# Layer 0 of a two-layer graph network: VectorE makes the target one-hots of the next even group ahead of the list codes

## The chip, the cores and the metric

The kernel runs on one core of one Trainium2 chip. The metric is the device time of one execution in microseconds (us), the median of several runs. The core has five engines that run in parallel, each with an instruction queue of its own that is worked through in order: TensorE (PE, matrix products; its weight loads are listed as PEld), VectorE (DVE), ScalarE (ACT), GpSimd (POOL, which issues the indirect gathers here) and SyncE (SP, which issues the plain DMA transfers). They meet through semaphores: an instruction waits until a counter has reached a value that another engine's instruction raises.

## The reference

There are 12500 nodes with 64 features, and 212500 edges sorted by target, with 64 features each:

```python
agg = segment_sum(x[src], dst, 12500)                     # layer 0
x = layernorm(x + relu((x + agg) @ W1 + b1) @ W2 + b2)
m = gelu(concat(x[src], edge_attr) @ W_msg + b_msg)       # layer 1
agg = segment_sum(m, dst, 12500)
x = layernorm(x + gelu(((1 + eps) * x + agg) @ W_upd + b_upd))
```

The change concerns layer 0 alone: the gather x[src] and the sum over each node's incoming edges.

## The kernel before

**Tiles, groups, half steps.** 128 edges are a tile, 8 tiles a group, and there are 208 groups. One half step j works on two groups, the even group g = 2j and the odd group g - 1 before it; layer 0 has 104 half steps, written out one behind the other (`half_step0` of each engine). What an engine does in a half step, and in which order, is written by hand, and the queues keep that order.

**Sum of a group.** Since edges are sorted by target, a group's targets lie in a window of 96 nodes. VectorE makes the target one-hots of a group (`make_onehot`, L969: 128 partitions by 8 x 96 comparisons), TensorE multiplies the edges' rows with them (`sum_group`, L1459, 8 products recorded as 16 instructions), and VectorE adds the result to the accumulator (`add_group`, L983). There are two buffers of target one-hots; the one-hots of group g + 2 go where those of g were, so `make_onehot(0, g + 2)` waits for the sum of g, as `add_group(0, g)` does too. TensorE's sum of group g + 1 waits until the one-hots of g + 2 exist.

**Rows by gather.** Even groups (and all of the first 16) get their source rows by indirect DMAs of GpSimd, 8 per group.

**Rows by slots.** Odd groups from 17 on get them otherwise, in slabs of 64 tiles. A hop (`hop`, L1504) is two products of a slot one-hot with a table of all nodes' rows; ScalarE copies each hop's result to the buffer `stage` (L760), and SyncE writes it to memory. For every second hop TensorE spreads the next row numbers (`spread_row_no`, L1486) and VectorE makes the next slot one-hot from them (`slot_onehot`, L1116). The hops of a half step (6 or 7 in most, 4 at the end of a slab) are spread over 8 turns, and each engine's code names the turns 0 to 7 in the places where they come. `pick_rows` (L1547, L1551) then picks the edges' rows out of loaded slots and out of a gathered list; it needs the rank one-hots of VectorE (`rank_onehots`, L1130) and the list one-hots of ScalarE (`list_onehot`, L734 to L743), which ScalarE computes from the same numbers after L1130. ScalarE copies the picked rows (L767), and the odd group's sum waits for that copy.

**Units.** The numbers that all this needs are prepared unit by unit, 16 tiles each. Half steps 0 to 7 prepare a whole unit each. From 8 to 87 a unit takes two half steps: the first (j even) counts ranks, with marks on VectorE (`mark_bins`, L1041), a product (`count_ranks`, L1563) and a reduction on VectorE (`take_ranks`, L1048), four of each per unit; the second (j odd) takes the last count, and then VectorE makes the list codes (`make_codes`, L1078 to L1095, in which L1088 is four comparisons of 128 x 512 that make the unit's list one-hots `in_list`). TensorE multiplies these (`sum_lists`, L1583 and L1587), and VectorE reads the result in `keep_lists` (L1102 to L1108). Half steps 88 to 103 prepare nothing, and from 96 on there are no hops.

**Nodes.** From j = 10 on finished nodes are worked off in between (`center`, `scale0`, `add_bmsg`, `split_y` on VectorE, with products on TensorE).

Of the kernel before, what the change touches and what calls it, by code (L numbers as in the profile page):

```python
# [39 lines left out]
def gnn_kernel(nc, x, src, dst, edge_attr, w1, b1, w2, b2, w_msg, b_msg, w_upd, b_upd, eps, out):  # L40
# [22 lines left out]
    n_groups = iters * SLOTS  # L63
# [82 lines left out]
    def hops_at(j, turn):  # L146

        all_of = hops_of(j)
        turns_of = TURNS - 3 if slab_ends(j) else TURNS
        return all_of[len(all_of) * turn // turns_of:len(all_of) * (turn + 1) // turns_of]  # L150
# [6 lines left out]
    def next_chunk(at):  # L157

        c = at // HOPS + 1
        return c if at % HOPS == 0 and c % hops else None  # L160
# [14 lines left out]
    with ExitStack() as ctx:  # L175
# [267 lines left out]
        def node_turn(step):  # L443

            return (step - LAG, step * STEP - 3, 1) if step >= LAG else None
# [453 lines left out]
        def _(dve):  # L899
# [219 lines left out]
            def slot_onehots(n, j, turn):  # L1119
                for at in hops_at(j, turn):  # L1120
                    if next_chunk(at) is not None:
                        slot_onehot(n, next_chunk(at))

            def rank_onehots(n, hh):
                s, b = L[n], hh % SLOTS
                dve.wait_ge(s.code_spread, hh + 1)
                if hh >= SLOTS:
                    dve.wait_ge(s.picked, hh - SLOTS + 1)
                if n == 0:
                    nc.vector.tensor_scalar(pick[0:BINS, b, 0, :], code_ps[0:BINS, :], part_col[0:BINS, 0:1], None,  # L1130
                                            ALU.is_equal).then_inc(s.rank_pick, 1)
                    return
                nc.vector.tensor_tensor(  # L1133
                    pick[0:BINS, b, 0:RANKS, :],
                    code_ps[0:BINS, :].rearrange("p (a e) -> p a e", a=1).to_broadcast([BINS, RANKS, LIST * P]),
                    part_col[0:BINS, :].rearrange("p (r a) -> p r a", a=1).to_broadcast([BINS, RANKS, LIST * P]),
                    ALU.is_equal).then_inc(s.rank_pick, 1)
# [31 lines left out]
            def scale0(s, j, n):  # L1169
                scale(s, j, n, x1)  # L1170
# [45 lines left out]
            def half_step0(j):  # L1216
                m, g = j - lead, 2 * j
                turn = node_turn(j // 2)
                un, part = prep_unit(j)
                first, second = un is not None and part != 1, un is not None and part != 0  # L1220
                if slab_starts(j) is not None:
                    slot_onehot(0, slab_starts(j))
                if first:
                    mark_bins(un, 0)
                slot_onehots(0, j, 0)
                if j >= 1:
                    add_group(0, g - 1)
                if m >= 0:
                    rank_onehots(0, 2 * m + 1)
                slot_onehots(0, j, 1)  # L1230
                make_onehot(0, g + 1)
                for c in (2 * j, 2 * j + 1):
                    if c < x_chunks:
                        split_x(c)
                if j == flag_at:
                    list_flag()
                if turn and j % 2 == 1:
                    scale0(N[0], turn[0], turn[2])
                slot_onehots(0, j, 2)
                if first:  # L1240
                    take_ranks(un, 0)
                    mark_bins(un, 1)
                elif second:
                    take_ranks(un, 3)
                    find_over(un)
                slot_onehots(0, j, 3)
                add_group(0, g)
                if 0 <= m + 1 < n_e:
                    rank_onehots(0, 2 * m + 2)
                slot_onehots(0, j, 4)  # L1250
                if first:
                    take_ranks(un, 1)
                    mark_bins(un, 2)
                elif second:
                    make_codes(un)
                if j == flag_at:
                    merge_flags()
                slot_onehots(0, j, 5)
                if g + 2 < n_groups:
                    make_onehot(0, g + 2)  # L1260
                if turn and j % 2 == 0:
                    center(N[0], turn[0], turn[2])
                for k in (6, 7):
                    slot_onehots(0, j, k)
                if first:
                    take_ranks(un, 2)
                    mark_bins(un, 3)
                    if second:
                        take_ranks(un, 3)
                        find_over(un)  # L1270
                        make_codes(un)
                        keep_lists(un)
                elif second:
                    keep_lists(un)
                if turn and j % 2 == 1:
                    add_bmsg(N[0], turn[0], turn[2])
                    split_y(N[0], turn[0], turn[2])
# [5 lines left out]
            for j in range(halves):  # L1283
                half_step0(j)
# [560 lines left out]
```

## Time and profile before

| | before |
|---|---|
| median of 3 runs | 3044.65 us (3041.39 to 3050.74) |
| the profiled execution's own time | 3040.15 us |
| its span in the trace | 3038.3 us |
| mean granted TensorE clock | 0.867 of full speed |
| stage of layer 0 with slots and units | about 250 to 1400 us |
| layer 1 | from about 1550 us on |

The profile is one execution, recorded by the hardware. Busy time is the time in which an engine worked on an instruction. The granted clock is the share of TensorE's full speed that the chip allowed; 0.50 is 1.2 GHz and 1.00 is 2.4 GHz. In a timeline each row is an instruction, or several of one line in a row, with its start, its duration, and in brackets how long the engine had been idle before and what ended that. A table of waits adds up such idle times by who waited for whom. Durations overlap a little on VectorE and ScalarE, since the next instruction starts while the last is still being written, so the time that an instruction takes on its queue is best read from start to start.

### The profile page before, as it was taken

To read this page: it belongs to the slowest core of one execution; us is meant where nothing else is said; L and a number is where in the kernel's file an instruction comes from. 1 tells how busy PE (TensorE), PEld (TensorE's weight loads), DVE (VectorE), ACT (ScalarE), POOL (GpSimd) and SP (SyncE) were. 2 spreads that over 40 slices of the span, in tenths; PEclk is the share of its full clock that TensorE was granted. 3 is DMA by queue.
4 is the path that set the end of the run, shared out by engine and by line. 5 is a ranking of instruction groups with operands and counts; after the bars stand their busy time and mean duration, and the time that the engine had idled before them with its cause. 6 is when DMAs were issued, how large, how long until landed. Compare 5 with 4: busy or idle time off the path is not lost.

```text
span 3038.3 us, 84502 instructions
## 1 busy us (share of the span) xinstructions
PE 2294.3 (76%) x31810; PEld 2067.1 (68%) x31810; DVE 2070.8 (68%) x4538; ACT 1722.9 (57%) x3309; POOL 2100.5 (69%) x2188
## 2 busy tenths in 40 slices
PE   3256777878788777877724688888888888888886
PEld 2145777777777777766614578787777787787776
DVE  6566888888889888875412466666666666666654
ACT  1024666666666666666501366666666666666664
POOL 4557777777777777777637766677677666776675
PEclk6567899888888888888856799999999999999998
DMA  3224555545555554555332466676677677676763
GB/s 104 91 71 101 127 128 129 131 123 134 125 131 130 127 129 125 134 128 129 75 101 58 123 153 159 156 171 159 160 164 172 154 164 161 160 165 153 165 151 82
DMA packets 714681, 402.72 MB, mean 133 GB/s; under 512 B 573425, under 2 KB 678589, under 8 KB 714030
## 3 DMA queue, kind: packets, MB, share of 16 engines
q1 hardware_dynamic: 644648, 319.56, 41.1%
q0 software_dynamic: 69632, 77.73, 13.6%
q8 instruction: 262, 4.29, 0.6%
q14 instruction: 139, 1.14, 0.1%
HBM read 263.09 MB, written 133.99 MB: 131 GB/s over the span
## 4 chain that ended last, share of the span: by engine, by line
PE 42%; DVE 22%; ACT 12%; issue 12%; POOL 7%; DMA 4%; DVEq 1%; SPq 0%; ACTq 0%; POOLq 0%
PE psum L1459 19%; POOL rows L652 7%; PE psum L1724 6%; DVE pick L1133 4%; PE psum L1504 4%; ACT stage L760 3%; ACT away L736 3%; DVE pick L1130 3%; DVE in_list L1088 3%; PE psum L1547 3%; DMA shared<-in_edge_attr 2%; PE psum L1525 2%; DVE onehot L969 2%; DVE slot_pick L1116 2%; PE psum L1486 2%
## 5 line engine op out<-in xcount | busy, mean ns | idle before, releaser
L652 POOL DMA_INDIRECT rows<-in_x,src_idx x896 | 888.9, 992 | 343.2 <-issue 266.0
L652 POOL DMA_INDIRECT rows<-msg_table,src_idx x896 | 845.7, 944 | 327.1 <-issue 273.7
L760 ACT CAST stage<-psum 128x384 bf16<-128x384 f32 x1200 | 536.2, 477 | 625.7 <-PE psum L1504 622.5
L1504 PE MATMUL psum<-table,slot_pick 125*128 125x192 bf16 x2400 | 412.3, 255 | 291.3 <-ACT stage L760 209.2
L1116 DVE TENSOR_SCALAR slot_pick<-psum,part_col 125x512 bf16<-125x512 f32 x600 | 446.7, 745 | 98.4 <-PE psum L1486 93.4
L983 DVE TENSOR_TENSOR acc<-acc,psum 64x48 f32 x832 | 165.0, 198 | 476.8 <-PE psum L1459 461.6
L1547 PE MATMUL psum<-slots,pick 100*128 100x64 bf16 x9216 | 478.6, 195 | 3.7 <-issue 2.3
L1547 PEld LDWEIGHTS psum<-slots,pick 100*128 100x128 bf16 x9216 | 426.1, 99 | 9.8 <-issue 4.4
L736 ACT ACTIVATE away<-psum,part 128x512 f32<-128x512 f32 x384 | 262.5, 684 | 284.8 <-DVE pick L1133 283.5
L1504 PEld LDWEIGHTS psum<-table,slot_pick 125*128 125x128 bf16 x2400 | 180.9, 101 | 348.6 <-DVE slot_pick L1116 163.2
L969 DVE TENSOR_TENSOR onehot<-psum,dst_loc 128x768 f32<-128x768 f32 x416 | 394.8, 949 | 3.0 <-issue 1.0
L1551 PE MATMUL psum<-list_rows,pick 128*128 128x64 bf16 x4608 | 395.6, 194 | 0.0
L1459 PE MATMUL psum<-onehot,shared 128*64 128x96 f32 x3322 | 375.2, 275 | 9.3 <-issue 8.5
L1459 PEld LDWEIGHTS psum<-onehot,shared 128*64 128x64 f32 x3322 | 334.4, 157 | 43.3 <-issue 32.8
L1724 PE MATMUL psum<-wedge_diag,shared 128*128 128x128 f32 x1664 | 260.4, 306 | 74.8 <-ACT shared L830 70.0
L1724 PEld LDWEIGHTS psum<-wedge_diag,shared 128*128 128x128 f32 x1664 | 226.3, 211 | 92.3 <-ACT shared L830 86.7
L667 POOL DMA_INDIRECT list_rows<-msg_parts,list_idx x192 | 181.1, 943 | 152.5 <-PE psum L1551 110.3
L743 ACT ACTIVATE pick<-away,iota_n 128x512 bf16<-128x512 f32 x384 | 274.2, 714 | 6.3
L1303 DVE TENSOR_TENSOR shared<-psum,rows 128x512 f32<-128x512 f32 x112 | 77.5, 692 | 254.2 <-PE psum L1724 140.3
L1486 PE MATMUL psum<-slot_row,ident_b 100*128 100x128 bf16 x2400 | 244.1, 226 | 7.6 <-DVE slot_row L1108 7.6
L1551 PEld LDWEIGHTS psum<-list_rows,pick 128*128 128x128 bf16 x4608 | 248.6, 99 | 0.0
L667 POOL DMA_INDIRECT list_rows<-x_parts,list_idx x192 | 182.3, 949 | 93.7 <-issue 49.8
(148 smaller groups left out, 3915.2 us busy)
## 6 DMA issues: line engine op xcount, KB each, us to landing
slot_rows<-stage SPq DMA_DIRECT2D x600, 192.0 KB
slots<-slot_rows SPq DMA_DIRECT2D x192, 600.0 KB
shared<-in_edge_attr SPq DMA_DIRECT2D x207, 256.0 KB
rows<-in_x,src_idx POOLq DMA_INDIRECT x896
rows<-msg_table,src_idx POOLq DMA_INDIRECT x896
x_parts<-table SPq DMA_DIRECT2D x1, 4687.5 KB
table<-msg_parts SPq DMA_DIRECT2D x1, 4687.5 KB
msg_parts<-shared SPq DMA_DIRECT2D x47, 96.0 KB
```

The source lines that it names most:

```text
L652: pool.indirect_dma_start(out=rows[:, h, k * d:(k + 1) * d], out_offset=None, in_=from_table, in_offset=bass.IndirectOffsetOnAxis(ap=src_i ...
L667: pool.indirect_dma_start(out=list_rows[:, e, k, :], out_offset=None, in_=from_parts, in_offset=bass.IndirectOffsetOnAxis(ap=list_idx[:, 2 ...
L736: nc.scalar.activation(away[:, :], code_ps, ACT.Abs, bias=part_1[:, 0:1]).then_inc(s.list_away, 1)
L760: nc.scalar.copy(stage[:, b, part * hop_f:(part + 1) * hop_f], hop_ps[n][at % 2]).then_inc(s.staged, 1)
L969: nc.vector.tensor_tensor(onehot[:, h, :, :], iota_ps.rearrange("p (a n) -> p a n", a=1).to_broadcast([P, GROUP, WINDOW]), dst_loc[:, g * ...
L1116: nc.vector.tensor_scalar(slot_pick[:, b, :], row_no_ps[0:ROWS, :], part_col[0:ROWS, 0:1], None, ALU.is_equal).then_inc(s.slot_pick, 1)
L1459: last = nc.tensor.matmul(sums_ps, of_tile(k), onehot[:, g % SLOTS, k, :], start=k == 0, stop=k == k_last)
L1486: last = nc.tensor.matmul(row_no_ps[:, i * SLOT:(i + 1) * SLOT], ident_b[0:BINS, b:b + 1].to_broadcast([BINS, P]), slot_row[:, k, :], star ...
L1504: last = nc.tensor.matmul(hop_ps[n][at % 2][:, i * d3:(i + 1) * d3], slot_pick[:, chunk % SLOTS, c * SLOT:(c + 1) * SLOT], table[:, chunk ...
L1547: nc.tensor.matmul(to, pick[0:BINS, b, r, edges], slots[:, e, t * RANKS + r, k * d:(k + 1) * d], start=fresh and i == r == k == 0, stop=Fa ...
L1551: last = nc.tensor.matmul(to, pick[:, b, RANKS, edges], list_rows[:, e, hh % 2, k * d:(k + 1) * d], start=False, stop=k == PARTS - 1, skip ...
L1724: last = nc.tensor.matmul(to[:, k * P:(k + 1) * P], eat[:, h, k * P:(k + 1) * P], wedge_diag[:, :], start=alone_in_bank or k == 0, stop=al ...
```

## The change

In `half_step0` of VectorE the call of `make_onehot(0, g + 2)` moves from behind the slot one-hots of turn 5 to directly behind `add_group(0, g)` and the rank one-hots:

```diff
                 add_group(0, g)
                 if 0 <= m + 1 < n_e:
                     rank_onehots(0, 2 * m + 2)
+                if g + 2 < n_groups:
+                    make_onehot(0, g + 2)
                 slot_onehots(0, j, 4)
                 if first:
                     take_ranks(un, 1)
                     mark_bins(un, 2)
                 elif second:
                     make_codes(un)
                 if j == flag_at:
                     merge_flags()
                 slot_onehots(0, j, 5)
-                if g + 2 < n_groups:
-                    make_onehot(0, g + 2)
                 if turn and j % 2 == 0:
                     center(N[0], turn[0], turn[2])
```

The call, its operands and its waits stay the same, and so do the queues of the other engines. On VectorE's queue, in a second half step with 6 hops (j mod 8 = 1 or 5; L1130 are the rank one-hots, L969 the target one-hots, L1078 to L1095 the list codes, L1116 a slot one-hot, L1102 the first read of `keep_lists`), the two pieces of the difference are, the first ahead of the list codes:

```order
 L983 TENSOR_TENSOR acc<-acc,psum 64x48
 L1130 TENSOR_SCALAR pick<-psum,part_col 100x512
+L969 TENSOR_TENSOR onehot<-psum,dst_loc 128x768
 L1078 SCALAR_TENSOR_TENSOR code<-psum,code 128x16
 L1080 SCALAR_TENSOR_TENSOR list_at<-psum,over 128x16
```

and the second behind them:

```order
 L1088 TENSOR_TENSOR in_list<-iota_n,list_at 128x512 x4
 L1095 SCALAR_TENSOR_TENSOR codes<-code 128x16
-L1116 TENSOR_SCALAR slot_pick<-psum,part_col 125x512
-L969 TENSOR_TENSOR onehot<-psum,dst_loc 128x768
-L1116 TENSOR_SCALAR slot_pick<-psum,part_col 125x512
+L1116 TENSOR_SCALAR slot_pick<-psum,part_col 125x512 x2
 L1102 COPY code<-psum 128x4
 L1104 SCALAR_TENSOR_TENSOR list_idx<-psum,code 128x4
```

The target one-hots, which stood between two slot one-hots behind the list codes, now stand ahead of the codes. On the same queue in a first half step (j mod 8 = 2 or 6; L1048 and L1041 are a count's reduction and a mark, L1147 begins the node work):

```order
 L983 TENSOR_TENSOR acc<-acc,psum 64x48
 L1130 TENSOR_SCALAR pick<-psum,part_col 100x512
-L1116 TENSOR_SCALAR slot_pick<-psum,part_col 125x512
-L1048 TENSOR_REDUCE ranks<-psum 128x4
-L1041 TENSOR_TENSOR in_bin<-iota_n,row_bin 128x400
-L969 TENSOR_TENSOR onehot<-psum,dst_loc 128x768
+L969 TENSOR_TENSOR onehot<-psum,dst_loc 128x768
+L1116 TENSOR_SCALAR slot_pick<-psum,part_col 125x512
+L1048 TENSOR_REDUCE ranks<-psum 128x4
+L1041 TENSOR_TENSOR in_bin<-iota_n,row_bin 128x400
 L1147 TENSOR_TENSOR v<-psum,nodes 128x128
 L1152 TENSOR_REDUCE total<-v 128x2
```

Here a slot one-hot, a reduction and a mark now stand behind the target one-hots.

## Rows read from the trace of the kernel before

**Rows 1.** The page, part 1: busy us, share of span, instructions of each engine.
```profile
PE 2294.3 (76%) x31810; PEld 2067.1 (68%) x31810; DVE 2070.8 (68%) x4538; ACT 1722.9 (57%) x3309; POOL 2100.5 (69%) x2188
```

**Rows 2.** Stage 250 to 1400 us: length, busy of PE, PEld, DVE, ACT, POOL; clock, DMA, GB/s.
```profile
250.00:1400.00 1150.00, 909.93 (x13727) 821.96 (x13727) 981.64 (x2485) 753.89 (x1528) 848.39 (x875) 0.88 0.52 128
```

**Rows 3.** Waits, 300 to 1400 us: who for whom, us in total, times, longest.
```profile
PE psum L1504 <- ACT stage L760: 91.1, 61, 2.3
...
PE psum L1504 <- DVE slot_pick L1116: 55.7, 29, 3.0
...
POOL list_rows L667 <- PE psum L1551: 43.9, 29, 3.3
...
PE psum L1583 <- DVE in_list L1088: 23.6, 10, 2.5
DVE code L1102 <- PE psum L1587: 22.0, 39, 1.1
```

**Rows 4.** Timeline, VectorE, pattern A: start, us, line, operation [idle before <- releaser].
```profile
607.01 2.49 DVE L1088 TENSOR_TENSOR in_list<-iota_n,list_at 128x512 bf16<-128x512 f32 x4
...
609.55 0.74 DVE L1116 TENSOR_SCALAR slot_pick<-psum,part_col 125x512 bf16<-125x512 f32 x1
610.21 0.94 DVE L969 TENSOR_TENSOR onehot<-psum,dst_loc 128x768 f32<-128x768 f32 x1
611.07 0.74 DVE L1116 TENSOR_SCALAR slot_pick<-psum,part_col 125x512 bf16<-125x512 f32 x1
612.07 0.16 DVE L1102 COPY code<-psum 128x4 f32<-128x4 f32 x1 [0.26 <-PE psum L1587]
```

**Rows 5.** Timeline, TensorE, pattern A, early and at the stretch's end.
```profile
610.34 0.34 PE L1504 MATMUL psum<-table,slot_pick 125*128 125x192 bf16 x2 [2.81 <-DVE slot_pick L1116]
...
611.96 2.82 PE L1459 MATMUL psum<-onehot,picked 128*64 128x96 f32 x16
...
1296.98 0.34 PE L1504 MATMUL psum<-table,slot_pick 125*128 125x192 bf16 x2 [2.81 <-DVE slot_pick L1116]
```

**Rows 6.** Timeline, VectorE, pattern C.
```profile
583.15 0.94 DVE L969 TENSOR_TENSOR onehot<-psum,dst_loc 128x768 f32<-128x768 f32 x1
584.54 0.16 DVE L1102 COPY code<-psum 128x4 f32<-128x4 f32 x1 [0.44 <-PE psum L1587]
```

**Rows 7.** Timeline, TensorE, pattern C.
```profile
583.20 0.55 PE L1583 MATMUL psum<-row_bin,in_list 128*128 128x2 bf16 x16 [2.38 <-DVE in_list L1088]
```

**Rows 8.** Timeline, VectorE, pattern B.
```profile
635.36 0.95 DVE L969 TENSOR_TENSOR onehot<-psum,dst_loc 128x768 f32<-128x768 f32 x1
```

**Rows 9.** Timeline, TensorE, pattern B.
```profile
635.48 0.34 PE L1504 MATMUL psum<-table,slot_pick 125*128 125x192 bf16 x2 [2.08 <-ACT stage L760]
635.65 0.56 PE L1583 MATMUL psum<-row_bin,in_list 128*128 128x2 bf16 x16
```

**Rows 10.** Timeline, VectorE, a first half step.
```profile
620.34 0.74 DVE L1116 TENSOR_SCALAR slot_pick<-psum,part_col 125x512 bf16<-125x512 f32 x1
...
621.96 0.95 DVE L969 TENSOR_TENSOR onehot<-psum,dst_loc 128x768 f32<-128x768 f32 x1
```

**Rows 11.** Timeline, TensorE, two first half steps (623.50 and 650.23).
```profile
623.50 0.34 PE L1504 MATMUL psum<-table,slot_pick 125*128 125x192 bf16 x2 [1.06 <-ACT stage L760]
624.36 1.53 PE L1459 MATMUL psum<-onehot,picked 128*64 128x96 f32 x16 [0.53 <-ACT picked L767]
...
650.23 0.33 PE L1504 MATMUL psum<-table,slot_pick 125*128 125x192 bf16 x2 [1.81 <-ACT stage L760]
```

**Rows 12.** Waits, 45 to 260 us.
```profile
PE psum L1459 <- DVE onehot L969: 2.4, 2, 1.2
```

**Rows 13.** Timeline, VectorE, one of the first eight half steps.
```profile
97.77 0.57 DVE L1048 TENSOR_REDUCE ranks<-psum 128x4 f32<-128x400 f32 x1 [0.28 <-PE psum L1563]
...
101.39 0.57 DVE L1048 TENSOR_REDUCE ranks<-psum 128x4 f32<-128x400 f32 x1 [0.61 <-PE psum L1563]
```

**Rows 14.** Stage view of 612 to 615 us, columns as in rows 2.
```profile
612.00:615.00 3.00, 3.00 (x20) 2.77 (x20) 2.45 (x11) 0.00 (x0) 2.39 (x3) 0.50 0.36 74
```

## The prediction

> **What bounds the kernel now.** I read the page's busy shares first. No engine is full: TensorE 76%, GpSimd 69%, VectorE 68% [rows 1]. The change touches layer 0 alone, so I cut out that stage. From 250 to 1400 us VectorE is busy 981.64 of 1150 us, 85%, TensorE 909.93, GpSimd 848.39, and the mean granted clock is 0.88 [rows 2]. VectorE is the fullest, but full is not the same as bound, so the third view is who waits for whom in 300 to 1400 us [rows 3]. TensorE waits in three places: its slot-row products (L1504) for ScalarE's stage copy, 91.1 us in 61 waits; the same products for VectorE's slot one-hots (L1116), 55.7 us in 29; the list products (L1583) for VectorE's list one-hots (L1088), 23.6 us in 10. VectorE waits for the slot-row numbers at L1102 39 times, 22.0 us. So the engines hand the work back and forth, and what decides is which hand-over is last in each half step. The fourth view, the timelines, tells that. GpSimd waits 43.9 us for TensorE's list picks [rows 3], and no row there has TensorE waiting for gathered rows, so the gathers follow the loop and give it nothing to hide a delay in.
>
> Half steps j = 8 to 87 prepare one unit of tiles every two half steps. I call the even one the "first" and the odd one the "second"; there are 40 of each.
>
> **The step that moves.** `make_onehot(0, g + 2)` is one instruction of VectorE (L969). Its cost on the queue is from its start to the next start: 610.21 to 611.07, 0.86 us [rows 4]. Nothing is added or removed, so the sum of VectorE's work stays. What passes behind it are the slot one-hots of turns 4 and 5, the counts and marks of a first half step, and `make_codes` of a second. The consumer of the moved one-hot is the sum of the next odd group, in the next half step. No row of 300 to 1400 us shows a wait of that sum for the one-hot; in 45 to 260 us there are 2, 2.4 us together [rows 12]. So being earlier is worth at most 2.4 us, and I take 0: those two are the one-hot of group g + 1, which does not move.
>
> **Second half steps, where the cost lies.** There are three patterns, by the number of hops.
>
> Pattern A (j mod 8 = 1 and 5, 20 half steps). VectorE makes the list one-hots from 607.01, then a slot one-hot at 609.55, then the target one-hots at 610.21, then another slot one-hot at 611.07 [rows 4]. TensorE has sat idle for 2.81 us until the first of these slot one-hots and goes on at 610.34; behind it come the list products, the slot-row numbers, and the next sum L1459 at 611.96 [rows 5]. VectorE resumes at 612.07, released by L1587 [rows 4]. Before, the target one-hots lay wholly beside TensorE's products. Afterwards they stand ahead of `make_codes`, TensorE starts 0.86 us later, and so does L1587, for which VectorE then waits. The wait is the same at the end of the stretch: 2.81 us in front of the product at 1296.98 [rows 5]. Cost 20 x 0.86 = 17.2 us.
>
> Pattern C (j mod 8 = 7, 10 half steps). TensorE waits 2.38 us for the list one-hots themselves and starts at 583.20 [rows 7], while VectorE is in the target one-hots from 583.15 and then still waits 0.44 us at L1102 [rows 6]. The cover is gone again: 10 x 0.86 = 8.6 us, and the wait at L1102 should grow from 0.44 to 1.3 us.
>
> Pattern B (j mod 8 = 3, 10 half steps). Here ScalarE's stage copy is last: the hop starts at 635.48, the list products at 635.65 [rows 9]. The target one-hots start at 635.36, so the list one-hots are done just before [rows 8]. Done 0.86 us later they are ready at about 636.25, and the list products slip by 0.6 us; another cycle of the same pattern gives 0.5. I take 0.55: 5.5 us.
>
> Is a delay of the second half step won back? The next work of both engines hangs on L1587: TensorE's sum, VectorE's add and rank one-hots, and through these ScalarE's copies. The delay is handed on whole. Together 31.3 us.
>
> **First half steps, at nothing.** With j mod 8 = 2 and 6 the slot one-hot of turn 4 (620.34) [rows 10] now starts 0.86 us later, and the hop that needs it too. But the last hop waits 1.06 us for ScalarE's stage copy and starts at 623.50 [rows 11]. ScalarE's work hangs on the rank one-hots, which stay in front of the moved instruction. So 0.86 of the 1.06 us are used up, and 0.2 us is left. With j mod 8 = 0 and 4 the same hop waits 1.81 us [rows 11], and the slot one-hot needed for it slips by 0.86: hidden. If that cover were gone, it would cost 40 x 0.86 = 34 us more. Half steps 88 to 95 have no unit and the same ScalarE wait, 96 to 103 have nothing between the two places: 0.
>
> **The first eight half steps.** There the moved instruction stood between a mark and the following count. Without it VectorE must wait for TensorE's count, as it does for 0.61 us where nothing lies between [rows 13]; it gains the 0.28 us that it now waits ahead of the earlier count [rows 13]. Net 0.33 us in the four half steps without hops, 1.3 us. In the four with hops the price lies between 0.33 and the whole 0.86; I take 0.45, near the lower end because part of the later waits are there already. That is 1.8 us. Together 3.1 us, at worst 4 x 0.33 + 4 x 0.86 = 4.8.
>
> **TensorE's clock.** After the 2.81 us of idle time the granted clock falls from full to 0.50 (1.2 instead of 2.4 GHz) for 612 to 615 us [rows 14], and L1459 takes 2.82 us instead of the 1.53 us of the fast groups [rows 5, 11]. An idle stretch longer by 0.86 us can make this wider. Lower bound 0, since the sum behind it is at the low clock already; upper bound, one more fast group of sums turned slow in every third of 40 half steps, 13 x (2.82 - 1.53) = 17 us. I take 3 us, near the lower end, because the idle stretches that I see are already followed by a low stretch.
> The Trainium skill, "TensorE: Matmul & The Clock Gate", section "Why this matters for your kernels", asks that idle gaps between bursts be kept short, since a long one throws the clock back to the low level. The trace agrees in kind: 2.81 us of idle and then 0.50.
>
> **Sum.** 17.2 + 8.6 + 5.5 + 3.1 + 3 = 37.4 us. The profiled execution took 3040.15 us, so it would take 3077.5. The median of the three timed runs is 3044.65, 4.5 us above; with the same difference the median after is 3044.65 + 37.4 = 3082 us, 1.2% more.
>
> **Rivals.**
> (a) The clock charges more. The longer idle stretches cost 10 to 25 us instead of 3: 3089 to 3104. For it: the sums of first half steps run at full clock (1.53 us [rows 11]) and would lose by it. Against: the sums right behind the long idle stretch are slow already. Chance 0.14.
> (b) Only part arrives. If the delays of B and some of A are taken up in a wait for ScalarE that I have not seen, 10 to 22 us remain: 3055 to 3067. For it: 91.1 us of TensorE's waits are for ScalarE [rows 3]. Against: these follow VectorE's rank one-hots and move along. Chance 0.11.
> (c) No change. VectorE does the same work, at 85% the fullest engine; if that alone set the time, an exchange of order would cost nothing: 3040 to 3053. Against: TensorE's idle 2.81 us ends exactly behind the instructions that are pushed back. Chance 0.06.
> The Trainium skill's rule, "Perfetto Trace Analysis", section "Identifying the Most-Contended Engine", takes the engine of highest occupancy as the bottleneck, and by it the result would be (c). The waits in the trace speak against it here.
> (d) Faster. The next odd sum (L1459) really waits for the target one-hots in places that the trace puts down to ScalarE's copy (`picked`), 0.53 us in a first half step [rows 11]. An earlier one-hot would remove up to 40 x 0.53 = 21 us. It decides if the one-hot ends later than that copy, and if then the delays of the second half steps (31 us) are hidden too. In that case 3023 to 3040. Against: in the trace the one-hot starts at 621.96 and lasts 0.95 us [rows 10], and the sum starts only at 624.36 [rows 11], 1.45 us after it. Chance 0.03.
> (e) The main forecast, 3068 to 3096: 0.66.
> That the change doesn't do what it says I exclude: in the order of VectorE's queue the instruction stands where the diff puts it, and no other queue differs.
>
> **Numbers.** The likeliest is 3082. Range: (e), and the nearer halves of (a) and (b), 3062 to 3098. A measurement of this kernel can tell about 0.3% (9 us) from no change, so slower means above 3054: (a), (b), (e), 0.91; within 0.3%, 0.06; faster 0.03.
>
> **What would show it.** Right: the stretch of layer 0 grows by 31 to 37 us, layer 1 does not; the idle time before the hop of pattern A goes from 2.81 to 3.67 us, before L1583 in C from 2.4 to 3.2; the wait at L1102 grows by about 0.8 us in B and C; the last hop of a first half step still starts released by ScalarE. Wrong: if TensorE's wait in A stays 2.8 us, if the first half steps grow too (then the sum lacks up to 34 us), or if the mean granted clock of 250 to 1400 us falls by 0.02 or more, which is rival (a).

## The result and the profile after

| | before | after |
|---|---|---|
| median of 6 runs | 3043.02 us (3026.90 to 3050.74) | 3080.99 us (3065.48 to 3090.07) |
| ratio, 95% interval | | 1.0139 (1.0116 to 1.0162) |
| the profiled execution's own time | 3040.15 us | 3090.07 us |
| span in the trace | 3038.3 us | 3088.2 us |
| mean granted TensorE clock | 0.867 | 0.860 |

The change makes the kernel 1.4% slower, 38 us by the medians and 42 us (35 to 49) by the ratio; the forecast was 3082 us. The profiled execution after is the longest of its six, 9 us over their median, so the two traces differ by 50 us in all, more than the medians do. I come back to that.

Every engine has as many instructions as before. VectorE's busy time grew by 3.5 us, but TensorE's by 21 us, by the page of the kernel after, part 1 (compare [rows 1]):

```profile
PE 2315.3 (75%) x31810; PEld 2084.4 (67%) x31810; DVE 2074.3 (67%) x4538; ACT 1723.8 (56%) x3309; POOL 2101.5 (68%) x2188
```

To compare the same work, I take the stretch from `keep_lists` of the last one-step unit to that of the last unit (from a start of L1102 to another, 40 units, half steps 8 to 87). The stage view of it, with the columns of [rows 2], before:

```profile
259.31:1324.96 1065.65, 849.99 (x12833) 768.28 (x12833) 926.15 (x2352) 699.31 (x1416) 784.61 (x808) 0.88 0.52 127
```

and after:

```profile
260.64:1360.68 1100.04, 860.10 (x12833) 775.09 (x12833) 929.33 (x2352) 700.51 (x1416) 784.15 (x808) 0.87 0.50 123
```

The counts of instructions are the same on every engine, and the stretch is 34.4 us longer. Before it the first eight half steps are 1.3 us longer. These 36 us are the cost in layer 0. VectorE computes the first result of layer 1 at 1788.4 us before and at 1825.1 after, 36.7 us later.

That 34.4 us are 0.86 us per unit is a coincidence, since two of the 40 units are not like the others. The first (half steps 8 and 9) contains TensorE's waits for gathered rows, and it took 35.58 us before and 34.15 after. The unit of half steps 80 and 81 took 30.79 us in the trace before, 28.80 after, and 27.3 to 29.1 us in the traces of all experiments. The other 38 units, from one start of L1102 to the next, grew by 37.8 us together, 0.99 us each.

Who waits in that stretch, by the groups of TensorE's instructions (line, shapes, count | busy us, mean ns | idle before and its releasers), before:

```profile
L1504 PE MATMUL psum<-table,slot_pick 125*128 125x192 bf16 x1000 | 175.2, 258 | 138.2 <-ACT stage L760 79.0 <-DVE slot_pick L1116 58.5
...
L1459 PE MATMUL psum<-onehot,rows 128*64 128x96 f32 x1296 | 127.3, 253 | 8.0 <-DMA rows<-in_x,src_idx 7.3 <-issue 0.5
...
L1587 PE MATMUL psum<-rank_row,in_bin 128*100 128x2 bf16 x640 | 47.6, 204 | 0.0
...
L1583 PE MATMUL psum<-row_bin,in_list 128*128 128x2 bf16 x640 | 22.3, 164 | 23.6 <-DVE in_list L1088 23.6
```

and after:

```profile
L1504 PE MATMUL psum<-table,slot_pick 125*128 125x192 bf16 x1000 | 176.5, 260 | 138.3 <-DVE slot_pick L1116 92.9 <-ACT stage L760 45.0
...
L1459 PE MATMUL psum<-onehot,rows 128*64 128x96 f32 x1296 | 126.8, 252 | 3.4 <-DMA rows<-in_x,src_idx 3.2 <-issue 0.2
...
L1587 PE MATMUL psum<-rank_row,in_bin 128*100 128x2 bf16 x640 | 59.9, 223 | 0.0
...
L1563 PE MATMUL psum<-in_bin,rank_b 128*128 128x400 bf16 x160 | 54.0, 337 | 14.6 <-DVE in_bin L1041 14.6
...
L1583 PE MATMUL psum<-row_bin,in_list 128*128 128x2 bf16 x640 | 23.8, 167 | 36.2 <-DVE in_list L1088 36.2
```

The hops' idle time is the same in sum, 138 us, but 34 us of it have gone over from ScalarE's name to VectorE's. The equal sum hides two opposite things. In pattern A the waits for the slot one-hot grew from 56.2 to 73.9 us, which is a real cost. In the first half steps ScalarE's share fell by about 34 us, and VectorE's rose by 16.7 us at the hops and by 14.6 us at the count products (L1563). The timelines show both.

**Pattern A after** (the half step of [rows 4, 5], here 11.7 us later). TensorE:

```profile
622.00 0.50 PE L1504 MATMUL psum<-table,slot_pick 125*128 125x192 bf16 x2 [3.71 <-DVE slot_pick L1116]
...
622.72 0.61 PE L1583 MATMUL psum<-row_bin,in_list 128*128 128x2 bf16 x16
623.19 1.52 PE L1587 MATMUL psum<-rank_row,in_bin 128*100 128x2 bf16 x16
624.64 2.82 PE L1459 MATMUL psum<-onehot,picked 128*64 128x96 f32 x16
```

and VectorE:

```profile
617.30 0.95 DVE L969 TENSOR_TENSOR onehot<-psum,dst_loc 128x768 f32<-128x768 f32 x1
...
618.62 2.57 DVE L1088 TENSOR_TENSOR in_list<-iota_n,list_at 128x512 bf16<-128x512 f32 x4
...
621.20 0.74 DVE L1116 TENSOR_SCALAR slot_pick<-psum,part_col 125x512 bf16<-125x512 f32 x1
...
624.75 0.16 DVE L1102 COPY code<-psum 128x4 f32<-128x4 f32 x1 [1.04 <-PE psum L1587]
```

The target one-hots stand ahead of the codes, the wait is 3.71 us where it was 2.81 [rows 5], and now VectorE idles 1.04 us at L1102 where it idled 0.26 [rows 4]. The products behind the wait are slower too: L1587 takes 1.52 us.

**Patterns C and B after.** TensorE in C (594.04) and B (648.20):

```profile
594.04 0.59 PE L1583 MATMUL psum<-row_bin,in_list 128*128 128x2 bf16 x16 [3.20 <-DVE in_list L1088]
...
648.20 0.34 PE L1504 MATMUL psum<-table,slot_pick 125*128 125x192 bf16 x2 [2.09 <-ACT stage L760]
648.94 0.59 PE L1583 MATMUL psum<-row_bin,in_list 128*128 128x2 bf16 x16 [0.41 <-DVE in_list L1088]
```

C waits 3.20 us for 2.38 [rows 7]. B has the old wait for ScalarE and a new one of 0.41 us behind it, where the list products followed at once [rows 9].

**First half steps after**, TensorE, j mod 8 = 2 or 6 (634.71 to 637.08) and 0 or 4 (661.99, 663.28):

```profile
634.71 0.34 PE L1504 MATMUL psum<-table,slot_pick 125*128 125x192 bf16 x2 [0.80 <-DVE slot_pick L1116]
...
636.21 0.34 PE L1504 MATMUL psum<-table,slot_pick 125*128 125x192 bf16 x2 [0.20 <-ACT stage L760]
637.08 1.53 PE L1459 MATMUL psum<-onehot,picked 128*64 128x96 f32 x16 [0.52 <-ACT picked L767]
...
661.99 0.34 PE L1563 MATMUL psum<-in_bin,rank_b 128*128 128x400 bf16 x1 [0.71 <-DVE in_bin L1041]
663.28 0.33 PE L1504 MATMUL psum<-table,slot_pick 125*128 125x192 bf16 x2 [0.95 <-ACT stage L760]
```

TensorE waits for VectorE for 0.80 us and then only 0.20 us for ScalarE, where it had waited 1.06 us for ScalarE [rows 11]. The end is still ScalarE's. So in the first half steps about 31 us of idle time have changed names, from ScalarE to VectorE, without making them longer.

### The profile page after: what moved, and what is told of

Same layout as the page of the kernel before. It is cut to its first block, busy times and chain, and to the rows that moved or that the text cites. A ratio compares the mean times of both kernels' runs of the same rounds, so it can differ in the third digit from the quotient of the medians.

```text
span 3088.2 us, 84502 instructions
## 1 busy us (share of the span) xinstructions
PE 2315.3 (75%) x31810; PEld 2084.4 (67%) x31810; DVE 2074.3 (67%) x4538; ACT 1723.8 (56%) x3309; POOL 2101.5 (68%) x2188
## 4 chain that ended last, share of the span: by engine, by line
PE 41%; DVE 25%; issue 11%; ACT 10%; POOL 5%; DMA 5%; DVEq 1%; SPq 1%; ACTq 0%; POOLq 0%
PE psum L1459 19%; PE psum L1724 5%; POOL rows L652 5%; DVE pick L1133 5%; DVE onehot L969 4%; DVE in_list L1088 3%; PE psum L1504 3%; ACT stage L760 3%; ACT away L736 3%; DVE pick L1130 3%; DMA shared<-in_edge_attr 3%; PE psum L1547 2%; DVE slot_pick L1116 2%; PE psum L1525 2%; PE psum L1587 2%
## 5 line engine op out<-in xcount | busy, mean ns | idle before, releaser
L1116 DVE TENSOR_SCALAR slot_pick<-psum,part_col 125x512 bf16<-125x512 f32 x600 | 446.7, 744 | 108.9 <-PE psum L1486 107.0
L1547 PE MATMUL psum<-slots,pick 100*128 100x64 bf16 x9216 | 473.3, 194 | 3.2 <-issue 3.2
L1547 PEld LDWEIGHTS psum<-slots,pick 100*128 100x128 bf16 x9216 | 422.1, 99 | 8.5 <-issue 3.6
L969 DVE TENSOR_TENSOR onehot<-psum,dst_loc 128x768 f32<-128x768 f32 x416 | 394.7, 949 | 3.2 <-issue 1.0
L1459 PE MATMUL psum<-onehot,shared 128*64 128x96 f32 x3322 | 382.4, 278 | 10.7 <-issue 10.0
L1459 PEld LDWEIGHTS psum<-onehot,shared 128*64 128x64 f32 x3322 | 340.6, 159 | 44.7 <-issue 34.5
```

Of the source, the lines that this page charges most:

```text
L969: nc.vector.tensor_tensor(onehot[:, h, :, :], iota_ps.rearrange("p (a n) -> p a n", a=1).to_broadcast([P, GROUP, WINDOW]), dst_loc[:, g * ...
L1116: nc.vector.tensor_scalar(slot_pick[:, b, :], row_no_ps[0:ROWS, :], part_col[0:ROWS, 0:1], None, ALU.is_equal).then_inc(s.slot_pick, 1)
L1459: last = nc.tensor.matmul(sums_ps, of_tile(k), onehot[:, g % SLOTS, k, :], start=k == 0, stop=k == k_last)
L1547: nc.tensor.matmul(to, pick[0:BINS, b, r, edges], slots[:, e, t * RANKS + r, k * d:(k + 1) * d], start=fresh and i == r == k == 0, stop=Fa ...
```

## The experiments

Each was timed against the kernel before on the same chip; the ratio is to that, with its 95% interval. "Stretch" is the stretch of 40 units in its trace, between the same two starts of L1102's instruction; it is 1065.65 us before. "38 units" is how much the steady units of it took more than before. Single traces differ there by some 4 us: moving the one-hots in the first eight half steps changes nothing in these units, and they still took 4.1 us more. In the copied rows of an experiment the line numbers are its own, some lines on from the ones used so far.

| kernel | ratio | stretch, us | 38 units, us |
|---|---|---|---|
| the change | 1.0139 (1.0116 to 1.0162) | 1100.0 | +37.8 |
| in second half steps only | 1.0134 (1.0110 to 1.0158) | 1104.1 | +41.3 |
| in first half steps only | 1.0016 (1.0000 to 1.0032) | 1064.1 | +0.5 |
| in the first eight only | 1.0004 (0.9986 to 1.0021) | 1065.1 | +4.1 |
| in pattern A only | 1.0084 (1.0060 to 1.0109) | 1088.1 | +25.4 |
| in patterns B and C only | 1.0075 (1.0053 to 1.0098) | 1082.2 | +21.8 |
| behind the codes | 1.0100 (1.0076 to 1.0124) | 1089.9 | +24.0 |
| spare comparison ahead of the codes | 1.0135 (1.0102 to 1.0167) | 1102.2 | +39.6 |
| spare comparison behind them | 1.0035 (1.0018 to 1.0053) | 1071.7 | +12.0 |
| slot one-hot ahead of the codes | 0.9938 (0.9915 to 0.9961) | 1045.1 | -14.0 |
| slot-row products first | 0.9887 (0.9864 to 0.9911) | 1033.4 | -30.0 |
| both of these | 0.9877 (0.9857 to 0.9897) | 1031.0 | -29.9 |
| the change on slot-row products first | 0.9955 (0.9939 to 0.9970) | 1051.8 | -11.2 |

### Which half steps pay

The first three split the change by half steps. Their edit is one condition:

```diff
                     rank_onehots(0, 2 * m + 2)
+                early = j >= lead and j % 2 == 1
+                if early and g + 2 < n_groups:
+                    make_onehot(0, g + 2)
                 slot_onehots(0, j, 4)
...
                 slot_onehots(0, j, 5)
-                if g + 2 < n_groups:
+                if not early and g + 2 < n_groups:
                     make_onehot(0, g + 2)
```

with `j % 2 == 0` for the first half steps and `j < lead` for the first eight.

**Second half steps only.**

> The target one-hots move ahead only in the 40 second half steps (j odd, 9 to 87, and the odd ones behind them); the first half steps and the first eight keep the old order. Theory (the list codes of second half steps are what the engines wait for): nearly the whole loss is here, +31 to +35 us over the kernel before, in the trace pattern A waits 3.67 us, pattern C 3.2 us. Rival 1 (the loss comes from first half steps or from VectorE's work in general): under +12 us. Rival 2 (the first eight half steps carry part): +25 us or less.

Measured +1.34%, 41 us (33 to 48): the whole loss, and somewhat above the 31 to 35 us expected, as the 41.3 us of the 38 units are. Both rivals fall. In the trace pattern A waits 73.8 us in 20 half steps, 3.69 us each.

**First half steps only.**

> The target one-hots move ahead only in the first half steps (j even, from 8 on). Theory: ScalarE's stage copy covers it, 0 (-5 to +5 us); TensorE's last hop of a first half step then waits 0.2 us (pattern j mod 8 = 2, 6) and about 0.95 us (0, 4) for ScalarE instead of 1.06 and 1.81, with the rest of the wait put down to VectorE. Rival 1 (first half steps lose too): +17 to +34 us.

Measured +0.16%, 0 to 10 us, and the stretch is 1.6 us shorter in the trace. The rival of 17 to 34 us falls. Its timeline of TensorE shows the cover used up to 0.20 us, as in the trace after:

```profile
622.55 0.34 PE L1507 MATMUL psum<-table,slot_pick 125*128 125x192 bf16 x2 [1.10 <-DVE slot_pick L1116]
...
624.06 0.34 PE L1507 MATMUL psum<-table,slot_pick 125*128 125x192 bf16 x2 [0.20 <-ACT stage L760]
```

**The first eight only.**

> The target one-hots move ahead in the first eight half steps alone. The time can't show it (below 0.3%): 0 to +5 us. The trace can: in its half steps 0 to 3 the reduction waits 0.6 us for TensorE's count where it waited 0, and the 0.28 us ahead of the earlier count are gone; the first unit of the two-step kind then starts 1 to 3 us later. Rival: no shift, because the gathers set the pace of these half steps.

Measured 1.0004, no difference that can be told by the time. The timeline of VectorE in one of them (compare [rows 13]) has two waits of 0.61 us for the count and no longer the 0.28 us:

```profile
98.00 0.96 DVE L969 TENSOR_TENSOR onehot<-psum,dst_loc 128x768 f32<-128x768 f32 x1
...
100.53 0.57 DVE L1048 TENSOR_REDUCE ranks<-psum 128x4 f32<-128x400 f32 x1 [0.61 <-PE psum L1566]
...
102.20 0.57 DVE L1048 TENSOR_REDUCE ranks<-psum 128x4 f32<-128x400 f32 x1 [0.61 <-PE psum L1566]
```

The stretch of the units begins at 263.45 us; in nine traces with the old order there it begins at 258.3 to 260.2, in the change's own at 260.64. Against the middle of those nine the cost is 1.4 us by the one trace and 4.2 by the other, around the 3.1 us of the sum, and no sharper. The expectation had 1 to 3 us. Its rival may be right in part: the first unit behind, in which TensorE waits for gathered rows, took 33.10 us where it took 35.58, which would give more than half of the delay back; but that unit varies from 31.95 to 37.50 us between the traces, so this is not shown.

### Which instruction of a second half step is waited for

**Pattern A only** (`early = j >= lead and j % 4 == 1`).

> The target one-hots move ahead only in half steps with j mod 4 = 1 (pattern A, 20 with list codes). Theory: 20 x 0.86 = +17 us, 14 to 21. Rival (the losses of the patterns don't add up, because what one delays another takes up, or because TensorE's clock follows the whole period): clearly off 17, near 0 or near 34.

Measured +0.84% or 25 us (18 to 33), more than the 17.2 us of the sum; the stretch grew by 22.5 us.

**Patterns B and C only** (`j % 4 == 3`).

> The target one-hots move ahead only in half steps with j mod 4 = 3 (patterns B and C, 10 each with list codes). Theory: 8.6 + 5.5 = +14 us, 10 to 18. Rival as for pattern A alone: near 0 or near 34. The two together should give what moving them in all second half steps gives.

Measured +0.75% or 23 us (16 to 30), again more than the sum; the stretch grew by 16.5 us. The two ratios add to 1.0159, and together the patterns gave 1.0134; the intervals don't tell the one from the other. So the patterns add up roughly, and neither alone gives nothing or everything. The 38 units (+25.4 and +21.8 us) agree with the times, but not with the waits alone: TensorE's busy time in the stretch also grew, for the same 12833 products, by 7.0 us in the one and by 6.6 in the other.

**Behind the codes.**

```diff
+                late = not (j >= lead and j % 2 == 1)
+                if not late and g + 2 < n_groups:
+                    make_onehot(0, g + 2)
                 slot_onehots(0, j, 5)
-                if g + 2 < n_groups:
+                if late and g + 2 < n_groups:
                     make_onehot(0, g + 2)
```

> From the kernel before, the target one-hots go between the list codes and the slot one-hot of turn 5 in second half steps. Only pattern A has such a slot one-hot, so B and C keep their order. Theory (in A TensorE waits for the slot one-hot, in B and C for the list one-hots): the same as moving them in pattern A alone, +16 to +25 us. Rival (what counts in all patterns is when the list one-hots are done): 0, -5 to +5 us.

Measured +1.00% or 30 us (23 to 38), above the 16 to 25 us expected, though the interval reaches into them; the stretch is 24.2 us longer, as with pattern A alone (22.5). The rival falls: the list one-hots are done as early as before, and the loss of pattern A is there in full. What TensorE waits for in A is the slot one-hot, in C the list one-hots (and in B these too, once they are late). Its groups of TensorE show both, in the columns used above; 75.8 us for slot one-hots where it was 58.5, and the 23.8 us for the list one-hots unchanged:

```profile
L1507 PE MATMUL psum<-table,slot_pick 125*128 125x192 bf16 x1000 | 176.1, 259 | 154.6 <-ACT stage L760 78.4 <-DVE slot_pick L1116 75.8
...
L1586 PE MATMUL psum<-row_bin,in_list 128*128 128x2 bf16 x640 | 22.9, 165 | 23.8 <-DVE in_list L1088 23.8
```

### The same work in two places

Both add one comparison of 128 x 768 to VectorE in each second half step and move nothing. Its result is read by nobody.

```diff
+        spare = shared[:, 5 * GF:5 * GF + GROUP * WINDOW].rearrange("p (a n) -> p a n", n=WINDOW)
...
+            def spare_onehot(g):
+                nc.vector.tensor_tensor(
+                    spare,
+                    iota_n[:, 0:WINDOW].rearrange("p (a n) -> p a n", a=1).to_broadcast([P, GROUP, WINDOW]),
+                    dst_loc[:, g * GROUP:(g + 1) * GROUP].rearrange("p (g a) -> p g a", a=1)
+                    .to_broadcast([P, GROUP, WINDOW]), ALU.is_equal)
...
                     rank_onehots(0, 2 * m + 2)
+                if j >= lead and j % 2 == 1:
+                    spare_onehot(g)
```

and, for the other, the last two lines behind `make_onehot(0, g + 2)` in its old place.

**Ahead of the codes.**

> From the kernel before, with all of its order kept, a spare comparison of the same size (128 x 768, into an unused part of shared; nothing reads it) is added on VectorE directly ahead of the list codes in the second half steps. Theory (only the place counts): as much as the change, +30 to +42 us, though the target one-hots keep their old place. Rival (the loss comes from where the one-hots are missing, behind the codes, or from the earlier one-hots themselves): under +20 us.

**Behind the target one-hots.**

> The same spare comparison, but directly behind the target one-hots in the second half steps. Theory: VectorE waits there for TensorE's list products (0.26 to 0.9 us per unit at L1102) and again ahead of the add (0.2 to 0.7 us), so most of the 0.86 us is hidden: 0 to +12 us. Rival (VectorE is the bound, 85% busy, and each microsecond of its work costs one): +31 us or more, as ahead of the codes.

Measured +1.35% (41 us, 31 to 51) ahead and +0.35% (11 us, 5 to 16) behind; the stretch grew by 36.5 and by 6.0 us, its 38 steady units by 39.6 and by 12.0, for the same 34.6 us of VectorE's time (40 x 0.86 or 0.87). In the timeline of the first, VectorE, the spare comparison takes the place that the change gives to the target one-hots, while these stand where they did:

```profile
617.57 0.95 DVE L977 TENSOR_TENSOR shared<-iota_n,dst_loc 128x768 f32<-128x768 f32 x1
...
622.09 0.94 DVE L970 TENSOR_TENSOR onehot<-psum,dst_loc 128x768 f32<-128x768 f32 x1
```

In the second, VectorE's wait in front of `keep_lists` pays for most of it. It was 0.26 us in front of 612.07 [rows 4], and it is gone:

```profile
611.57 0.94 DVE L977 TENSOR_TENSOR shared<-iota_n,dst_loc 128x768 f32<-128x768 f32 x1
612.43 0.74 DVE L1124 TENSOR_SCALAR slot_pick<-psum,part_col 125x512 bf16<-125x512 f32 x1
613.25 0.16 DVE L1110 COPY code<-psum 128x4 f32<-128x4 f32 x1
```

Over the whole trace these waits fell from 38.8 us in 48 places to 16.8 in 12. So 22.0 of the 34.6 us were hidden in them, and the other 12.6 are about what the kernel lost.

The loss of the change needs nothing but 0.86 us of work ahead of the codes. It is no property of the target one-hots, and VectorE's 85% busy share does not make each microsecond of its work cost one.

### The other way round

**Slot one-hot ahead of the codes.**

```diff
                 elif second:
+                    slot_onehots(0, j, 5)
                     make_codes(un)
                 if j == flag_at:
                     merge_flags()
-                slot_onehots(0, j, 5)
+                if first or not second:
+                    slot_onehots(0, j, 5)
```

> From the kernel before, the other way round: in second half steps the slot one-hot of turn 5 goes ahead of the list codes. Its input is there before VectorE begins the codes. Theory: pattern A (20 half steps) no longer waits 2.81 us for the slot one-hot; the hop and the slot-row numbers move into the wait, ScalarE's stage copy (about 609.7 in the row of 610.34) becomes last for the hop, and the list products start about 0.2 to 0.6 us earlier, since the list one-hots are now 0.66 us later: -4 to -12 us. Rival (the codes are what all hangs on): +5 to +13 us.

Measured 0.62% faster, 19 us (12 to 26); the stretch is 20.6 us shorter, of which 14.0 lie in the 38 steady units. Right in its sign, and too low in size: the forecast was 4 to 12 us, and only the lowest end of the interval touches it. TensorE's busy time fell by 6.7 us, which the expectation had left out. In TensorE's groups the wait for slot one-hots has fallen from 58.5 to 1.8 us, and ScalarE's copy is last instead:

```profile
L1506 PE MATMUL psum<-table,slot_pick 125*128 125x192 bf16 x1000 | 174.7, 258 | 127.4 <-ACT stage L760 124.9 <-DVE slot_pick L1116 1.8
```

**Slot-row products first.** TensorE's L1587 needs only the marks and ranks that VectorE finished before the codes; it need not stand behind the list products. `code_step` says that VectorE has read the sums in the same bank.

```diff
+            def sum_slot_rows(un):
+                pe.wait_ge(code_step, 5 * un + 2)
+                for t in range(UNIT):
+                    nc.tensor.matmul(slot_row_ps[:, t * RANKS:(t + 1) * RANKS], in_bin[:, t, :],
+                                     rank_row[:, t, :], start=False, stop=True, skip_group_check=True)
...
-                                     row_bin[:, tile, :], start=t == 0, stop=t % LIST == LIST - 1,
+                                            row_bin[:, tile, :], start=False, stop=t % LIST == LIST - 1,
...
+                if second and not first:
+                    sum_slot_rows(un)
                 do_hops(0, j, 7)
```

In `sum_lists` the slot-row products are dropped; in the first eight half steps `sum_slot_rows` follows `sum_over`.

> From the kernel before, VectorE's order kept. TensorE multiplies the slot-row products (L1587, 16 products, 0.89 to 1.52 us), which need only what VectorE has made before the list one-hots, while it waits for these, ahead of the last hop. Behind the list one-hots there remain the list products alone. Theory (this stretch of the second half steps is the path in every unit): pattern A about 0.8 us, C 0.5 us (the slot-row read of the first half step behind it is then last), B 1.2 us earlier, since the target one-hots are then last for the next sum; in all -25 to -40 us. Rival (the stretch is not the path but its waits are): 0 to -10 us.

Measured 1.13% faster, 34 us (27 to 41). The rival falls. Not all of it lies in the second half steps: in the trace the stretch is 32.2 us shorter, and it also begins 10.4 us earlier, because the products go ahead in the first eight half steps too. (The traced execution is the fastest of its six, 15 us below their median, so the trace shows more than the time.) By pattern, from one sum behind the list products to the next in the 38 units, A gained 8.6 us, B 9.9 and C 10.8, where the theory gives about 14, 12 and 5. So the mechanism is there, but that its total fits is in part luck. TensorE's timeline in pattern A, with one row of VectorE: the products (L1582 here) lie in the old wait, and the sum starts 0.9 us after the hop, not 1.62 us [rows 5], and takes 1.51 us:

```profile
587.56 0.88 PE L1582 MATMUL psum<-rank_row,in_bin 128*100 128x2 bf16 x16
...
590.34 0.94 DVE L969 TENSOR_TENSOR onehot<-psum,dst_loc 128x768 f32<-128x768 f32 x1
...
590.47 0.34 PE L1504 MATMUL psum<-table,slot_pick 125*128 125x192 bf16 x2 [2.03 <-DVE slot_pick L1116]
590.65 0.39 PE L1486 MATMUL psum<-slot_row,ident_b 100*128 100x128 bf16 x4
590.87 0.54 PE L1589 MATMUL psum<-row_bin,in_list 128*128 128x2 bf16 x16
591.38 1.51 PE L1459 MATMUL psum<-onehot,picked 128*64 128x96 f32 x16
```

**Both.**

> The slot one-hot of turn 5 ahead of the list codes, and the slot-row products ahead of the last hop, together. Theory: in pattern A the target one-hots then end last (602.2 in the trace of the slot one-hot alone, where the sum starts at 602.52), so the two gains add up only in part: -35 to -50 us against the kernel before. Rival (they take the same time away): not more than the better of the two alone.

Measured 0.9877, 37 us faster. That lies in the range of the theory, but also at the rival's value: the stretch is 2.5 us shorter than with the slot-row products alone, the 38 units are level, the ratios can't be told apart, and the 20.6 us of the slot one-hot do not come on top. So the rival describes it better. It is the fastest kernel of the study by its median (3000.09 us), level with the one before it. In both VectorE no longer waits at L1102's instruction at all (0.0 us in the trace), which fits with VectorE being last there. TensorE also waits longer for gathered rows, 19.1 us with the slot-row products first and 18.0 with both, where it was 7.3 before; that can be another reason why the gains don't add up. Neither was tested by itself.

**The change on slot-row products first.**

> The change under study, on the kernel with the slot-row products first. Theory: with less of TensorE's work behind the codes, the late place of the target one-hots is itself partly on the path, so moving them ahead costs less than 0.86 us: A 0.8, C 0.4, B 0.3 us, together about +23 us (18 to 30) over that kernel, against +38 on the kernel before. Rival (a fixed price of the place): +34 to +40 us.

Against the kernel that it was made on, the ratio is 0.9955 to 0.9887, 0.7% or about 21 us (from the two medians: 20), and the stretches differ by 18.4 us. The theory said 23, the rival 34 to 40. The price of the early place depends on what stands behind it. The row of 590.34 above shows how: there the sum starts at 591.38, right behind the end of the target one-hots (591.28), so their late place had become part of the path, as the theory says.

## Why the prediction was right

**Pattern A, 17.2 us.** The waits for the slot one-hot in 20 half steps went from 56.2 to 73.9 us, +17.7 us. The step holds.

**Pattern C, 8.6 us.** A wait of 2.38 us became one of 3.20; over the ten half steps the waits went from 23.6 to 32.1 us, +8.5 us. The step holds.

**Pattern B, 5.5 us.** The new wait is 0.41 us, not 0.55: 4.1 us. Mis-sized by 1.4 us, since ScalarE covers a little more. The three together are 30.3 us by the waits, where the sum had 31.3.

**First half steps, 0.** The covers were used as the sum said, to 0.20 us where I said 0.2, and 0.95 where 1.81 less 0.86 is 0.95. Moving there alone gave 0 to 10 us, so nothing is excluded below 10 us by the timing, but the stretch did not grow.

**First eight half steps, 3.1 us.** 1 to 4 us by the traces. Not settled more closely.

**TensorE's clock, 3 us.** This is the term that was too small. Of the 34.4 us of the stretch, 24.3 are more idle time of TensorE and 10.1 are more busy time, 849.99 to 860.10 us, for the same 12833 products. In the two runs that move nothing in second half steps the busy time is 1.4 and 2.3 us above that of before, so 10.1 is hardly chance, though the split is rough, since the profile models the ends of products. L1587 itself became slower, 59.9 us busy for 47.6, +12.3 us for the same 640 products; other groups became faster, the picks L1547 most (204.5 to 196.8). The error did not show in the total because the three waits (30.3 us) were not wholly new idle time: elsewhere TensorE idled 6.0 us less, 4.1 of it in the waits for gathered rows at the start of the stretch (7.3 to 3.2). The prediction had taken the gathers to hide nothing, from rows that begin at 300 us; but in the traces without the slot-row change these waits vary from 3.2 to 8.1 us, so the 4.1 can also be chance.

The mechanism was only half right: I looked at the sum behind the products, and it is the products ahead of the sum that slowed down. One view of 622 to 624 us and 624 to 627 us of the kernel after, with the columns of [rows 14]:

```profile
622.00:624.00 2.00, 2.00 (x32) 1.98 (x33) 0.75 (x1) 0.48 (x1) 1.61 (x2) 0.50 0.40 82
624.00:627.00 3.00, 3.00 (x24) 2.98 (x24) 2.04 (x10) 0.00 (x0) 2.17 (x3) 0.50 0.20 47
```

The clock is at its lower level right from the hop at 622.00, after 3.71 us of idle time. In the same half step before, after 2.81 us, it was 0.99 of full speed from 610.3 to 612 us and 0.50 from 612 on, with L1587 over [rows 5, 14]. That was so in some half steps before and not in others: of the rows behind 300 us that show all 16 products of L1587, 14 of 35 took 0.89 us and 11 took 1.50 or more; after, 33 of 36 took 1.52.
The Trainium skill, "TensorE: Matmul & The Clock Gate", section "Why this matters for your kernels", warns of idle gaps between bursts; the traces agree, and here a wait of 2.81 us, from before the change, was already followed by the low clock.

**What I said of VectorE's wait at L1102** was the weakest reading. I expected about 0.8 us more in B and C and gave no number for A. In sum it went from 25.0 to 54.5 us in 41 waits; by the means B grew by 0.6 us, C by 1.4 and A by 0.4; C has 1.98 us for 0.44, A 1.04 for 0.26. I had reckoned with the lost cover and left out that the slower L1587 is what VectorE waits for.

**The rivals.** (a), a clock that charges 10 to 25 us: TensorE's slower products did charge 10.1 us, the lower end of it, but the time is not in its 3089 to 3104, and from 250 to 1400 us the mean granted clock fell from 0.88 to 0.87, not by the 0.02 that it named. (b), only part arrives, falls with the second half steps alone, 41 us. (c), no change, falls with the two spare comparisons: the fullest engine took the same work for 41 us in one place and for 11 in the other. The Trainium skill's rule of the most-contended engine ("Perfetto Trace Analysis", section "Identifying the Most-Contended Engine") points to VectorE in this stage, at 85%; here that occupancy did not tell how much of its work counts. (d), faster, falls: no wait for the target one-hots was there to be removed.

**The total.** 37.4 us were forecast, 38 were measured by the medians, with an interval of 35 to 49 by the ratio. So good a hit is partly luck: 7 us too little for TensorE's slower products stood against 6 us of idle time that fell away elsewhere. Pattern A alone and B with C alone both measured above their terms (25 for 17.2, 23 for 14.1 us), and so did the 38 steady units of the change, 37.8 us where 38 fortieths of the sum's 34.3 are 32.6.

## What to carry to other kernels

When an instruction moves ahead of others on an in-order queue, list what it is moved past and ask for each whether another engine idles for it; here the moved instruction cost its start-to-start time once in most of such places, however full its engine was, and 10 us on top because products behind the longer wait ran slower. Work that nobody waits for yet belongs behind the last result that another engine waits for, where that engine's answer hides it as far as it lasts (22 of 34.6 us here). And look at the same place from the other side: what TensorE did behind its wait, but could have done in it, was worth 34 us here, nearly as much as the change lost.

## What was not expected

The loop settled into a fixed cycle. After the change four units in a row took 109.0 to 109.5 us from the ninth unit on, with the same waits at L1102 (1.04, 1.32, 1.04, 1.98 us), while before they took 104.1 to 105.9 us, and 108.9 where the long unit of half steps 80 and 81 is among them.

Identical code of layer 1 does not take identical time. From its first result to its last it took 1246.3 us in the trace before and 1259.5 in the one after, and 1234.6 to 1255.7 in the traces of the twelve experiments, none of which touches it. Its 13.2 us are what the two traces differ by beyond layer 0 (50 us against 36.7). So only stretches of the same work were compared.

The pieces of patterns A and of B with C, moved alone, cost more than the waits that they add (25 and 23 us by the times against 17.2 and 14.1), and the slot one-hot ahead of the codes gained 19 us where I counted 4 to 12. In all three TensorE's busy time in the stretch changes the same way for the same products, by +7.0, +6.6 and -6.7 us, which is most of the difference for the first two and a good half of it for the third. I take that for the clock, but no run holds the clock fixed, so that it is the clock stays open.
